# A fused attention and feed-forward layer on eight cores: the steps of y are spread over fewer places

## The edit

`YCALLS` is the number of places over which the 159 entries of a block's list of steps (116 steps, the rest empty) are spread. It falls from 180 to 168 of Q's 192 places for block 0, and from 153 to 138 of gate/up's 168 products for blocks 1 to 3. No step, size or wait is changed.

```diff
 YSTEPS = [y_steps(b) for b in range(NSB)]
-YCALLS = [180, 153, 153, 153]
+YCALLS = [168, 138, 138, 138]
 
 
 def y_due(b, turn):
 
     s, calls = YSTEPS[b], YCALLS[b]
     lo, hi = (min(len(s), len(s) * t // calls) for t in (turn - 1, turn))
     return [x for x in s[lo:hi] if x is not None]
```

## The program it belongs to

```python
# x: (16, 2048, 1024) float32; 16 heads of 64; 3072 hidden columns
xn = layernorm(layernorm(x)) * ln_g + ln_b
q, k, v = xn @ Wq.T + bq, xn @ Wk.T + bk, xn @ Wv.T + bv
q = softmax(q, over the 64 numbers of a head)
k = softmax(k, over the 2048 tokens)
y = q @ (k.T @ v)                     # per head: (64 x 64) in the middle
x = x + (layernorm(x) + y)            # the residuals of the attention part
n = layernorm(x)
h = silu(n @ wg.T) * (n @ wu.T)       # int32 weights times 1/127
out = x + h @ wd.T
```

## The kernel as it stood

| what | before |
|---|---|
| median of three runs | 2947.52 us (2941.38 to 3468.1) |
| the profiled execution | 2927.82 us |
| its span on the slowest core | 2926.3 us |
| TensorE matmuls busy | 2861.2 us (98%) |
| VectorE busy | 1484.4 us (51%) |
| ScalarE busy | 877.5 us (30%) |
| GpSimd busy | 545.5 us (19%) |
| gate/up, first to last matmul start | 1101.8 to 2337.0 us |

### One profiled run, no edit

How to read it: one execution, slowest core, us unless ns; L and a number is a source line. 1 busy time by engine, 2 the same in 40 slices (tenths; PEclk the granted TensorE clock), 3 DMA queues, 4 the chain that set the end, 5 groups by cost and what they waited for, 6 DMA issues and landing times.

```text
span 2926.3 us, 41779 instructions; the slowest of 8 cores (2899.1 to 2926.3 us)
## 1 busy us (share of the span) xinstructions
PE 2861.2 (98%) x14298; PEld 1348.4 (46%) x14298; DVE 1484.4 (51%) x2202; ACT 877.5 (30%) x1134; POOL 545.5 (19%) x458
## 2 busy tenths in 40 slices
PE   7999999999999999999999999999999999999999
PEld 3444444444445444444444445444444444444444
DVE  6666555333212313655365635554333457777775
ACT  3222211000023323444344424442222323333332
POOL 0110122222111212222222222222122211110000
PEclk9999999999999999999999999999999999999999
DMA  6887788887647777787888797878544464444442
GB/s 202 223 235 206 223 220 258 208 222 204 195 141 214 209 213 251 194 231 214 269 215 211 191 274 209 216 203 233 194 120 122 135 215 144 145 154 152 147 144 94
DMA packets 450416, 574.32 MB, mean 196 GB/s; under 512 B 197888, under 2 KB 339728, under 8 KB 449312
## 3 DMA queue, kind: packets, MB, share of 16 engines
q1 hardware_dynamic: 430368, 502.36, 58.7%
q0 software_dynamic: 19552, 69.28, 9.5%
q10 hardware_dynamic: 288, 0.01, 0.0%
HBM read 348.73 MB, written 196.62 MB: 186 GB/s over the span
## 4 chain that ended last, share of the span: by engine, by line
PE 81%; DMA 7%; SPq 4%; DVE 4%; issue 2%; ACT 2%; DVEq 0%; POOL 0%; ACTq 0%; POOLq 0%
PE pb L561 52%; PE pb L347 16%; PE pb L522 10%; SPq L1570 2%; DMA nx<-s_n 2%; PE pb L496 2%; DMA s_g<-hf 1%; PE pb L399 1%; SPq L1582 1%; ACT t L1036 1%; DVE kst L723 1%; ACT hl L1043 1%; DMA nt<-npr 1%; DMA s_n<-nt_f 1%; DVE acc L668 1%
## 5 line engine op out<-in xcount | busy, mean ns | idle before, releaser
L561 PE MATMUL pb<-nx,ring 128*128 128x512 bf16 x5376 | 1178.7, 380 | 25.9 <-DMA nx<-s_n 20.0
L561 PEld LDWEIGHTS pb<-nx,ring 128*128 128x128 bf16 x5376 | 525.4, 98 | 651.8 <-issue 39.6
L347 PE MATMUL pb<-w,xt 128*128 128x512 bf16 x2976 | 654.1, 381 | 6.2 <-DMA xt<-hl 6.2
L561 PE MATMUL pb<-wdn,hr 128*128 128x512 bf16 x2688 | 580.6, 379 | 4.1 <-ACT ps L1204 2.3
L347 PEld LDWEIGHTS pb<-w,xt 128*128 128x128 bf16 x2976 | 289.7, 98 | 356.3 <-issue 15.7
L561 PEld LDWEIGHTS pb<-wdn,hr 128*128 128x128 bf16 x2688 | 262.8, 98 | 321.7 <-issue 5.0
L1204 ACT COPY ps<-pb 128x512 f32<-128x512 f32 x336 | 195.4, 584 | 588.9 <-PE pb L561 587.1
L1350 POOL TENSOR_TENSOR ps<-ps 128x512 f32<-128x512 f32 x112 | 154.3, 1377 | 999.1 <-ACT ps L1204 999.1
L522 PE MATMUL pb<-xt,w 128*128 128x512 bf16 x1536 | 335.6, 379 | 0.3 <-DMA xt<-s_xT 0.3
L1354 POOL TENSOR_TENSOR ps<-ps 128x512 f32<-128x512 f32 x112 | 155.3, 1387 | 416.4 <-ACT ps L1204 416.4
L522 PEld LDWEIGHTS pb<-xt,w 128*128 128x128 bf16 x1536 | 150.3, 98 | 176.0 <-issue 0.4
(11 more groups left out here) (105 smaller groups left out, 1940.5 us busy)
## 6 DMA issues: line engine op xcount, KB each, us to landing
ring<-s_wgu SPq DMA_DIRECT2D x96, 896.0 KB, 6.3
s_g<-hf SPq DMA_DIRECT2D x192, 256.0 KB, 7.1
hb<-s_g SPq DMA_DIRECT2D x64, 768.0 KB, 6.1
x<-x SPq DMA_DIRECT2D x64, 512.0 KB, 7.0
xt<-s_xT SPq DMA_DIRECT2D x64, 512.0 KB, 7.4
nx<-s_n SPq DMA_DIRECT2D x28, 1024.0 KB, 17.5
s_wgu<-wb SPq DMA_DIRECT2D x24, 896.0 KB, 7.3
s_n<-nt SPq DMA_DIRECT2D x75, 256.0 KB, 4.0
```

Of the source, the lines that this page charges most:

```text
L347: i = e.matmul(pb[bank], tile[:, a, k, :], wsl[slot][:, b, k, hs[h]], start=k == 0 and (a, b) == (0, 0), stop=last, skip_group_check=True)
L561: i = e.matmul(bank, lhsT, rhs, start=m in OPENS and n == 0, stop=n == len(pairs) - 1, skip_group_check=True)
```

## Expected

The prediction took TensorE as the bound, its matmuls filling 98% of the span. Saving 8 us in blocks 1 to 3 and block 0's 4.5 us, about 12 us, it forecast 2933 us, range 2914 to 2951.

## Measured

About level: a run takes 0.44% less time than it did.

The changed kernel takes 2930.44 us (median of six runs, lowest 2925.37) against 3100.77 us (median of six, lowest 2937.49). Both sets hold disturbed runs, which raise the second median; the undisturbed ones give a ratio of 0.9956, 95% interval 0.9935 to 0.9977, so about 13 us (the means are 2929.2 and 2942.1 us). The kernel became faster, clear of the measurement and within 2%.

A forecast was written before the change was run, and what follows sets the result against it.

The forecast's parts named there:

- the ceiling of the gain: TensorE's waits for token operands at the start of the four blocks: 20.0 us in twelve pieces, at most 0.7% gained.
- 8 us in blocks 1 to 3: Operand waits at the starts of gate/up blocks 1 to 3: some half of 15.5 us saved.
- the first loads about 3 us earlier: SyncE's queue before blocks 1 to 3: the first three operand loads go out about 3 us sooner.
- less crowding behind them: SyncE's queue behind the first three operand loads: less crowding, part of the 8 us expected in blocks 1 to 3.
- still wait for their products: Hidden stores ahead of the first three operand loads: still held by their products, limiting the gain in blocks 1 to 3.
- The last four loads still wait until the block before releases their buffers: Last four operand loads of a block: still held by buffers, so only some half of 15.5 us is saved.
- Some half of the 15.5 us of blocks 1 to 3: TensorE's operand waits at blocks 1 to 3: about half saved, 8 us.
- Block 0's wait: Operand wait at block 0, 4.5 us: should go, as steps end 12 places (about 15 us) sooner in Q.
- denser steps would delay ScalarE's evictions: Blocks 0 to 2: 0.5 us lost in each of 72 groups would cost 36 us, giving about 2980 us.
- 12 us saved: Whole kernel: sum of 8 us in blocks 1 to 3 and block 0's 4.5 us, about 12 us.
- Within 2%: Whole kernel: time changes by no more than 2%, chance 0.96; faster or slower by over 2%, 0.02 each.

## Looking back

### Why the prediction was right in direction and near in size, and wrong in its reason

Main cause: at the head of each gate/up block TensorE waited for token operands, 17.2 us over the four blocks on the average of the cores before, 6.7 and 3.6 us in two traces of the changed kernel. Around blocks 1 to 3 the waits came because SyncE issues everything in one order. Its queue stood at the last stores of y, each waiting for a turn to land, and so a weight load and the four stores of hidden tiles (the hidden stores) behind them went out some 4 us late: the hidden stores 19.8 us ahead of block 1, where the changed kernel issues them from 23.5 us ahead, on every core. The operand loads followed right behind and landed late with them: the first 5.8 us ahead of block 1 and the last 17.0 us into it. With the steps of y over earlier, the same loads landed 9.8 and 10.1 us ahead, and 14.2 and 12.9 us into the block, in the two traces.

- The prediction took the 20 us of operand waits of the profiled core for the ceiling of the gain. It held: about 13 us came by the times. By stage it is 15.7 us on one chip: the blocks that stayed as before in two kernels, one with only the steps in Q moved and one with only those in the blocks, add up to 1232.2 us, and the changed kernel has 1216.5. Of that, 13.3 us is the fall of the operand waits (3.4 and three times 4.5 us down to 3.6); the other 2.4 us are not traced to a wait.
- This is the step that failed: the prediction expected 8 us in blocks 1 to 3 from "the first loads about 3 us earlier" and "less crowding behind them". It gave the hidden stores ahead of these loads no part in the gain, as they "still wait for their products". The loads did go out earlier (20.6 us ahead of block 1 in place of 16.6, average of the cores), but that is not the reason. With the loads alone held back to 17.0 us ahead and all else as changed, the first still landed 10.0 us ahead, the waits stayed at 4.0 us and gate/up at 1218.5. With the weight load and the hidden stores held back too, to 20.1 us ahead, about as late as before the change, the first operand landed 6.6 us ahead and the waits of blocks 1 to 3 were 10.5 us. Before the change the hidden stores did not only wait for their products; they stood behind the stores of y. What makes up the rest of the 14.0 us is open: the transfers of y may add to it, and the two held kernels ran on different chips.
- "The last four loads still wait until the block before releases their buffers" was true of operands 3 and 4 (issued 9.8 and 8.3 us ahead of block 1 before, 10.1 and 8.4 after). But the moment of issue did not decide there either: operand 3 landed 16.7 us after its issue before, and 13.9 and 13.2 us after it in the two traces of the changed kernel. Operand 6 was held by the queue, not by its buffer: 0.6 us ahead before, 3.2 and 4.1 us ahead after. The wait for it is the longest of the four at block 1 before (1.7 of 4.5 us), and most of what is left there after (1.4 of 1.9 us and 1.0 of 1.1 us).
- "Some half of the 15.5 us of blocks 1 to 3" came near by luck: no step of the working gives the half. On the average of the cores there were 14.0 us; 7.3 of them went in the first trace and 10.4 in the second.
- Block 0's wait went entirely, as forecast (3.2 us on the average, 4.5 on the profiled core). With the steps moved in Q alone block 0 lasted 304.5 us, with those steps left late 309.2. Here too the start is not all: loads held to 21.6 us ahead, against 19.7 before, left no wait. The seven were then issued within 11 us in place of 17; what decides there was not tested.
- The prediction feared that denser steps would delay ScalarE's evictions, by up to 36 us. TensorE's waits for ScalarE's copies in gate/up rose from 0.6 us to 1.6 and 1.0 us in the two traces, on the average of the cores. A new wait was not foreseen: the query load of a block's second chunk stands behind the operand loads and hidden stores in the queue, and TensorE waits for it 3.0 us over the blocks in the first trace, 0.7 in the second.
- 2933 us was forecast and 2930.4 measured, within the range. With 12 us saved, 2933 supposes about 2945 us before; the three runs that the comparison counts have a mean of 2942.1. "Within 2%" holds as a bound, but it left unsaid that 12 us are more than the measurement's uncertainty here: the interval ends at 0.9977.

The Trainium skill, page "DMA: Bandwidth & Descriptors", section "Queues, rings and completion order", says that on each DMA engine a queue's descriptors are taken in the order of its ring. The traces agree: the first operand load, 1 MB, lands 10.4 us after its issue where SyncE began with the hidden stores 3.0 us ahead of it, and 7.1 us after it where it began with them 6.5 us ahead (average of the cores, block 1).

### What to carry to other kernels

When one engine issues transfers in order, a transfer that waits for data holds up all that stand behind it, here by some 4 us, and the urgent loads land late with them; look at what stands ahead of a late load, not only at the load's own time of issue. To test it, hold the load alone and then the load with its forerunners. Gains of a few us in 3000 are read from the stage where they arise, averaged over the cores, since spans of cores differ by more, here by 25 us.

### What the runs showed of the hardware

The time that SyncE takes to issue the same three 1 MB loads was 4.42 to 6.25 us right behind four hidden stores, and 1.46 us when it had issued nothing for 3.7 us since the last of these, although three of the four stores had not landed yet. Why is not shown.

Loads that were issued 0.5 us apart landed 3 to 4 us apart: with the loads held, the first three of block 1 were issued 17.0, 16.6 and 16.1 us ahead of it and landed 10.0, 6.2 and 2.8 us ahead (average of the cores).

In two of the profiled runs a pair of cores lost some 25 us in K and V (775.2 and 770.1 us in one run, on cores 0 and 1, where the six others took 745 to 755), with a lower granted clock. Core 0 and core 2 of the run with the steps moved in Q alone (stretch, its length, busy time and instructions of PE, PEld, DVE, ACT, POOL, granted clock, DMA share, GB/s):

```profile
100.00:200.00 100.00, 100.00 (x383) 41.44 (x381) 55.65 (x101) 24.43 (x28) 8.03 (x16) 0.81 0.73 190
```

```profile
100.00:200.00 100.00, 98.03 (x447) 44.16 (x455) 64.41 (x121) 30.43 (x34) 9.97 (x19) 1.00 0.81 230
```

TensorE was busy in both. On core 0 each stretch of 20 us from 60 to 220 us shows a granted clock of 0.81 of full speed, so it looks like a level of its own between 1.2 and 2.4 GHz, and not like a mixture of these two; core 2 was granted 1.00 in all of them. Just before, from 54 to 59 us, TensorE was busy on both cores for 5.00 and 4.95 us of 5. The two runs took 2941.28 and 2943.91 us, while the shortest runs of the same kernels took 2923 to 2929 us. What set it off is not known.
